# A transformer layer on one core: exp's scale from a register, and GpSimd's low half of x made later

**Profiler page.** How to read it: one execution, slowest core, us unless ns; L and a number is a source line. 1 busy time by engine, 2 the same in 40 slices (tenths; PEclk the granted TensorE clock), 3 DMA queues, 4 the chain that set the end, 5 groups by cost and what they waited for, 6 DMA issues and landing times.

```text
span 472.2 us, 7613 instructions
## 1 busy us (share of the span) xinstructions
PE 394.4 (84%) x2916; PEld 157.4 (33%) x2916; DVE 285.9 (61%) x558; ACT 361.3 (77%) x456; POOL 154.7 (33%) x216
## 2 busy tenths in 40 slices
PE   3897377788788888878896988888888989999995
PEld 3564312313123132111231311121113356666654
DVE  3999886545833418993134289939132295857665
ACT  1264079796989988989997799999999856556561
POOL 5559447513521114221120022020100245464562
PEclk9799559989999999999999999999999999999999
DMA  7400001100000000110000012101000000001011
GB/s 218 89 1 1 0 3 45 47 2 0 24 24 24 26 1 0 46 44 24 24 2 24 1 44 69 46 26 43 1 24 1 14 10 1 28 18 44 2 44 46
DMA packets 15563, 13.37 MB, mean 28 GB/s; under 512 B 6048, under 2 KB 12960, under 8 KB 15520
## 3 DMA queue, kind: packets, MB, share of 16 engines
q1 hardware_dynamic: 14272, 12.20, 8.2%
q10 hardware_dynamic: 1248, 0.59, 0.5%
HBM read 6.50 MB, written 2.10 MB: 18 GB/s over the span
## 4 chain that ended last, share of the span: by engine, by line
ACT 40%; PE 36%; DVE 12%; issue 8%; POOL 2%; DMA 1%; POOLq 0%; DVEq 0%; ACTq 0%
ACT probs L527 39%; PE pp L1098 11%; PE pp L1052 9%; PE pp L1035 5%; PE pp L1114 5%; PE pp L999 3%; POOL probs L461 2%; DMA x<-in_L_attn_x_dram 1%; DVE stats L575 1%; PE pp L964 1%; ACT stacks L301 1%; PE pp L1081 1%; DVE probs L796 1%; DVE nva L566 0%; DVE nvb L567 0%
## 5 line engine op out<-in xcount | busy, mean ns | idle before, releaser
L527 ACT ACTIVATE probs<-pp,escale 128x1024 f32<-128x1024 f32 (+3 forms) x320 | 284.0, 1037 | 23.8 <-PE pp L1035 23.7
L1052 PE MATMUL pp<-probs,vst 128*32 128x512 f32 (+3 forms) x1280 | 152.7, 548 | 4.5 <-POOL probs L461 3.5
L1035 PE MATMUL pp<-stacks 64*128 64x512 f16 (+3 forms) x640 | 107.0, 358 | 46.0 <-ACT probs L527 39.9
L461 POOL TENSOR_SCALAR_AFFINE_SELECT probs<-probs 128x256 f32<-128x256 f32 x128 | 62.8, 505 | 248.9 <-ACT probs L527 248.8
L1035 PEld LDWEIGHTS pp<-stacks 64*128 64x128 f16 x640 | 27.9, 93 | 182.6 <-ACT probs L527 153.5
L480 POOL TENSOR_TENSOR probs<-probs 128x512 f32<-128x512 f32 x28 | 42.7, 1524 | 35.7 <-ACT probs L548 35.6
L1098 PE MATMUL pp<-xh,qkv 128*128 128x512 f16 x128 | 48.5, 379 | 1.4 <-DVE probs L889 1.4
L1098 PE MATMUL pp<-xl,qkv 128*128 128x512 f16 x128 | 48.5, 379 | 0.0
L539 ACT ACTIVATE probs<-pp 128x512 f32<-128x512 f32 x32 | 19.1, 597 | 30.2 <-PE pp L1098 30.0
L1052 PEld LDWEIGHTS pp<-probs,vst 128*32 128x32 f32 x1280 | 25.5, 108 | 43.8 <-issue 29.5
L860 DVE COPY yraw<-pp 128x512 f32<-128x512 f32 x16 | 11.0, 690 | 47.8 <-PE pp L1052 47.8
(11 more groups left out here) (147 smaller groups left out, 399.4 us busy)
## 6 DMA issues: line engine op xcount, KB each, us to landing
x<-in_L_attn_x_dram SPq DMA_DIRECT2D x4, 512.0 KB, 9.7
w<-in_L_ffn_w_gate_up_dram SPq DMA_DIRECT2D x8, 256.0 KB, 2.7
ynum<-yraw SPq DMA_DIRECT2D x16, 128.0 KB, 2.7
yden<-yraw SPq DMA_DIRECT2D x16, 128.0 KB, 2.8
out_dram<-x SPq DMA_DIRECT2D x3, 512.0 KB, 3.0
w<-in_L_ffn_w_proj_dram SPq DMA_DIRECT2D x4, 256.0 KB, 2.8
out_dram<-x SPq DMA_DIRECT2D x4, 128.0 KB, 1.8
wqkv<-in_L_attn_Wq_dram ACTq DMA_DIRECT2D x1, 256.0 KB, 9.0
```

Of the source, the lines that this page charges most:

```text
L461: nc.gpsimd.affine_select(out=v, in_=v, compare_op=ALU.is_ge, fill=0.0, base=0, pattern=[[0, 2], [1, BLK]], channel_multiplier=-1).then_in ...
L527: nc.scalar.activation(probs_v[:, n % PRING, 2 * p:2 * p + 2, off:CH], pair(SLOT[("S", n, p)])[:, :, off:CH], ACT.Exp, scale=escale[:, 0:1 ...
L1035: ins = mm(pair(SLOT[u])[:, j, off:CH], kst[rows, i, BLK * s:BLK * (s + 1)], qst[rows, c % 2, RATIO // 2 * i + p, off:CH], start=True, sto ...
L1052: ins = mm(acc(i)[32 * r:32 * r + 32, off:CH], vst[:, s, i, :], probs_v[:, n % PRING, r, off:CH], start=s == 0, stop=n == LASTV[(c, i)])
```

**Timings so far.**

- median of 3 runs (lowest, highest): 475.31 us (474.42, 475.75)
- profiled execution, its own time: 474.05 us
- span of the profiled execution: 472.2 us
- PE busy: 394.4 us, 84%
- ACT busy: 361.3 us, 77%
- DVE busy: 285.9 us, 61%
- POOL busy: 154.7 us, 33%
- exp (ACT), 320 instructions: busy 284.0 us, mean 1,037 ns of one
- first exp starts, last exp starts: 62.5 us, 373.4 us
- chain of waits that ended last: ACT 40%, PE 36%, DVE 12%, issue 8%

**Reference program.**

```python
xn = _layernorm(x, axis=-1)
# attention
q_hat = q / (norm(q) + EPS);  k_hat = k / (norm(k) + EPS)
q_r = apply_rope(q_hat * alpha * sqrt(hd));  k_r = apply_rope(k_hat)
scores = einsum('bhtd,bhsd->bhts', q_r, k_r) / sqrt(hd)
attn = softmax(where(causal, scores, -inf))
y = einsum('bhts,bhsd->bhtd', attn, v) @ Wo + bo
# feed-forward
gate, up = split(einsum('bsd,hd->bsh', xn, ternary_quant(w_gate_up)))
h = silu(gate) * up
out = x + y + einsum('bsh,dh->bsd', rms_norm(h), ternary_quant(w_proj))
```

**Patch.** ScalarE waits for `escale` once before the steps, loads the four bytes of its first partition into a register, and each exp takes its scale from that register in place of the 128 x 1 column in SBUF. GpSimd no longer makes xl ahead of the masks: its four subtractions come behind the last mask of the first chunk and the copies of the values for the other chunks. The wait for all of xh stays where the subtractions were.

```diff
             values(0)
             rope_block(0)
-            for c in range(NCH):
-
-                cols = slice(CH * c, CH * (c + 1))
-                pool.wait_ge(xh_ready, CH // (2 * BLK) * (c + 1))
-                nc.gpsimd.tensor_tensor(xl[:, :, cols], xT[:, :, cols], xh[:, :, cols], ALU.subtract).then_inc(xl_ready, 1)
+            pool.wait_ge(xh_ready, PAIRS)
             for n, (c, i, s) in enumerate(steps):
...
                 if n == BPC * RATIO - 1:
                     for k in range(1, NCH):
                         values(k)
+                    for k in range(NCH):
+                        cols = slice(CH * k, CH * (k + 1))
+                        nc.gpsimd.tensor_tensor(xl[:, :, cols], xT[:, :, cols], xh[:, :, cols],
+                                                ALU.subtract).then_inc(xl_ready, 1)
...
+            act.wait_ge(escale_ready, 1)
+            exp_scale = nc.scalar.alloc_register("exp_scale")
+            nc.scalar.reg_load(exp_scale, escale[0:1, 0:1].bitcast(i32))
             for e in plan:
...
-                    if n == 0:
-                        act.wait_ge(escale_ready, 1)
...
                         nc.scalar.activation(probs_v[:, n % PRING, 2 * p:2 * p + 2, off:CH],
                                              pair(SLOT[("S", n, p)])[:, :, off:CH], ACT.Exp,
-                                             scale=escale[:, 0:1]).then_inc(probs_ready, 1)
+                                             scale=exp_scale).then_inc(probs_ready, 1)
```

**After the run.** New time over old: 0.9405, so faster.

The changed kernel takes 447.09 us (median of four, 446.48 to 447.89) beside 475.53 us of the kernel before on the same chip: a ratio of 0.9405, 95% interval 0.9382 to 0.9429, 28.4 us less.

A forecast was written before the change was run, and what follows sets the result against it. It took VectorE to bound 43 to 62 us and ScalarE the attention: 475.3 - 6.8 (start) - 0.5 (TensorE's clock) - 2 (exps behind waits) + 0.5 (moved subtractions), about 466.5 us, range 458 to 471.5 us.

The forecast's parts named there:

- in back-to-back exps the register brings about nothing: Exps in attention: scale fetch, about 142 ns, hidden under the exp before; gain only behind some 30 waits, 2 us counted.
- the case that exps without the operand still overlap: Exps in attention: without the operand they might still overlap, worth several us more; not in the sum.
- The start: Ahead of the first exp, 43 to 62 us: VectorE's four small operations each about 1.7 us shorter without xl, 6.8 us.
- TensorE's clock: Ahead of the first exp: TensorE's pause gets shorter, so its clock may stay up; 0.5 us gained.
- The new place of the subtractions: Behind the first chunk: the 9.2 us of subtractions fit GpSimd's 11.61 us idle before its next mask; 0.5 us lost.
- The rival: Exps reading a register aren't issued ahead: 50 ns lost 320 times, 16 us, giving 484 us; slower by over 0.3%: 0.08.

**Why the prediction was wrong.**

The change makes exp take its scale from a register instead of a 128 x 1 column in SBUF, and moves GpSimd's four subtractions for xl from ahead of the attention steps to behind the first chunk's masks. The forecast was 466.5 us, and 447.09 us was measured.

**The main cause of the outcome is the operand in SBUF.** Each exp of 1,024 elements that reads one keeps ScalarE about 86 ns longer by busy time over count. In a packed row, where each exp overlaps the next, the ends come 1,005 ns apart instead of 916, and an exp that starts behind a wait lasts 1,115 ns instead of 1,023: the cost is there back to back or not. With the register alone the kernel took 455.35 us instead of 475.52, and the busy time of its 320 exps fell from 284.0 to 257.2 us; with a column of zeros as the bias put beside the register it rose again to 284.2 us, and the time to 468.76 us; with two columns it was 312.4 us. The Trainium skill, ScalarE: Activation LUTs, section What ACT_TABLE_LOAD costs, states that each such pointer operand adds about 93 ns. The runs here agree: busy time gives 84 ns for the first one (26.8 us over 320) and 89 ns for the second, and the starts of packed exps of 1,024 elements come 903, 997 and 1,089 ns apart with none, one and two.

**The failed step: "in back-to-back exps the register brings about nothing".** It held the exps to gain only behind a wait, 2 us in all. With the register alone the kernel took 20.2 us less. The prediction did name the case that exps without the operand still overlap, but said only that it "would be worth several us more", and left it out of the sum. Two readings led there.

- An exp of 1,024 elements lasts 1,158 ns, but 224 of them kept the engine busy for 1,016 ns each, and the 142 ns between were taken for the fetch of the scale, hidden under the exp before. But the exps still overlap with the operand gone: 1,097 ns long, 930 ns of busy time, and an overlap of 167 ns. The overlap was never the fetch. The trace of before could show it, as the overlap is no fixed time there: it grows along a pass. At the pass's start two exps of 1,024 elements overlap by about 0.1 us, and 24 exps later by 0.3 us, while their starts stay 1.00 us apart:

```profile
283.50 1.11 ACT L527 ACTIVATE probs<-pp,escale 128x1024 f32<-128x1024 f32 x1 [0.18 <-PE pp L1035]
284.52 1.10 ACT L527 ACTIVATE probs<-pp,escale 128x1024 f32<-128x1024 f32 x1
...
307.44 1.30 ACT L527 ACTIVATE probs<-pp,escale 128x1024 f32<-128x1024 f32 x1
308.44 1.31 ACT L527 ACTIVATE probs<-pp,escale 128x1024 f32<-128x1024 f32 x1
```

- The 1,016 ns were held against 1,012 ns of a copy without such an operand. But that copy is one of two that stand alone: 1,012 ns is a whole length, with no neighbour to overlap with. A busy time per instruction in a packed row of exps was compared with the length of a lone one. Like with like, an exp behind a wait lasted 1,115 ns before, 103 ns more than the lone copy. The groups hid that copies overlap as well, since a group's busy time merges only its own instructions, and the packed copies alternate between two lines. The timeline of ScalarE before shows it:

```profile
28.95 0.59 ACT L501 COPY xT<-pp 128x512 f32<-128x512 f32 x1
29.44 0.59 ACT L502 CAST xh<-pp 128x512 f16<-128x512 f32 x1
```

Each lasts 590 ns, yet the second starts 490 ns behind the first. The lengths of the copies of 2,048 and 1,024 elements, 1,866 and 1,012 ns, give 0.834 ns an element, so 512 elements are 427 ns and a packed copy adds 63 ns. The 32 exps of a pass (one key/value head in the last chunk of queries) have 29,696 elements a partition, 24.77 us, and took 29.71 us: 154 ns above the elements each. 154 - 63 is 91 ns an exp, or 29 us for 320. Both numbers, 63 and 154 ns, could be had from the trace of before, and with them the forecast of the exps' busy time would have been off by 2 us (27.1 us measured). The same section of the Trainium skill has overlap and fetch as two separate things, both of about 93 ns. The runs here bear out that they are separate; the two copies overlap by 100 ns, which is near the page's figure, but packed exps by 100 ns at a row's start and up to 303 ns later with one operand, 422 ns with none, which is far above it.

**The start was right.** The four operations of VectorE were said to last as long as a subtraction of GpSimd beside them and to lose 1.7 us each without it, 6.8 us, with 0.5 us more from TensorE's clock. They fell from 2.28, 2.22, 2.01 and 2.18 us to 0.35, 0.43, 0.21 and 0.36 us, 7.3 us together. The first exp came 7.6 us earlier in the changed kernel; with the subtractions moved alone it came 8.1 us earlier and the time fell by 8.9 us. The Trainium skill, SBUF — State Buffer, section SBUF: two separate sides, tells of a port pair that VectorE and GpSimd share, held by one for its whole instruction. The trace agrees: a copy of 0.43 us lasts 2.22 us beside subtractions of 2.29 us. TensorE's clock gave less than its 0.5 us in the changed kernel. The 16 matmuls that turn the pieces just ahead of the first exp took 1.89 us before, at a granted clock of 0.50 of full speed (1.2 of 2.4 GHz), 1.77 us after the change at 0.55, and 1.40 us at 0.71 with the subtractions moved alone. Over the first chunk of the attention the granted clock was 0.84 after the change and 0.89 before.

**The new place of the subtractions costs nothing**, where 0.5 us was booked. With them moved alone, the time from the start of the first exp to the end of the last was 311.6 us (54.38 to 365.99), and 311.5 us before (62.45 to 373.94); GpSimd had 2.65 us left before its next mask.

**The rival, that an exp with a register is issued late and loses 50 ns, did not come about.** A packed exp with the register adds (26.90 - 24.77) / 32, about 67 ns to its elements, and a packed copy adds 63 ns.

**What the sum lacked: a part is given back at TensorE.** Of 27.1 us less busy time, 6.6 us came back as idle time of ScalarE ahead of exps, all but 0.3 us of which ends with TensorE's scores. Most of it, 3.7 us, lies between one pass and the next, behind the pass's last exps, which are the shortest. TensorE and ScalarE there, before:

```profile
282.23 0.85 PE L1052 MATMUL pp<-probs,vst 128*32 128x384 f32 x8
...
283.01 0.60 PE L1035 MATMUL pp<-stacks 64*128 64x512 f16 x4
283.50 1.11 ACT L527 ACTIVATE probs<-pp,escale 128x1024 f32<-128x1024 f32 x1 [0.18 <-PE pp L1035]
```

and after:

```profile
261.36 0.85 PE L1053 MATMUL pp<-probs,vst 128*32 128x384 f32 x8
...
262.14 0.61 PE L1036 MATMUL pp<-stacks 64*128 64x512 f16 x4
262.64 1.94 ACT L528 ACTIVATE probs<-pp 128x1024 f32<-128x1024 f32 x2 [0.50 <-PE pp L1036]
```

TensorE works its two groups off in the same time in both, 1.27 and 1.28 us from the first row's start to exp's; only ScalarE is done sooner and waits 0.50 instead of 0.18 us. The waits on the other side fell as this one grew: TensorE waited 39.9 us for exps ahead of scores before, 12.7 us after (line of the waiting matmul and of the exp, us in total, times, longest).

```profile
PE pp L1035 <- ACT probs L527: 39.9, 118, 0.8
```

```profile
PE pp L1036 <- ACT probs L528: 12.7, 40, 0.5
```

**What to carry to other kernels.**

Price a packed instruction by busy time over count in a stretch without gaps, or by the distance from end to end, and compare it only with the same measure of another one, never with the length of a lone instruction; where two lines alternate, their groups' busy times hide the overlap, and the timeline shows it. An operand of one value per partition in a ScalarE instruction cost 84 to 89 ns each time here, 8% of an exp of 1,024 elements: where the value is the same on all partitions, a register loaded once does the same, and a cost of it per exp was not to be seen here. Work that nobody needs soon and that holds up another engine's small operations belongs where that engine's work isn't on the path; here that was worth 8.9 us for the same instructions.

**What the runs showed of the hardware that was not expected.**

The mean recorded length of packed exps moves less than their cost. With none, one and two operands in SBUF it was 1,097, 1,158 and 1,235 ns for 1,024 elements, steps of 61 and 77 ns, while the busy time per exp was 930, 1,016 and 1,107 ns, steps of 86 and 91 ns. The lengths of exps that start behind a wait do move by the cost: 1,023, 1,115 and 1,204 ns, steps of 92 and 89 ns.

The difference lies in the overlap, which is no constant. The first pair of a row overlaps by 100 to 103 ns in all three cases. From there each exp is recorded longer than the one before it, by about 13, 8 and 6 ns with none, one and two operands, and the overlap grows up to 422, 303 and 259 ns. So in a row the starts come 903, 997 and 1,089 ns apart and the ends 916, 1,005 and 1,095 ns. Why the starts run ahead of the ends was not found out.
